# A transformer layer on one core: inverse sums sent by DMA, weight fold joined in, router turns moved

## The chip, the cores and the metric

The kernel runs on one core of a Trainium2 chip, in one launch. The metric is the device time of that launch in microseconds, smaller being better. Engines are named as the profile names them: PE (TensorE, matmuls), PEld (its weight loads), DVE (VectorE), ACT (ScalarE), POOL (GpSimd) and SP (SyncE, which here only issues DMAs).

## The reference

The input x is 16 sequences of 512 tokens with 128 features, in float32. Each passes one layer:

```python
x = x + layernorm(attention(layernorm(x)))
x = x + layernorm(moe(layernorm(x)))
```

Attention has 16 query heads and 4 key and value heads of 64. Every projection carries a low-rank part of rank 8, `x @ W.T + x @ A.T @ B.T * 2`; queries and keys are rotated (rope). The mixture of experts is computed for all tokens and all experts and then weighted:

```python
probs = softmax(xf @ router_w + router_b)
tw, ti = top_k(probs, 8); tw = tw / sum(tw)
routed = sum over 64 experts e of cw_e * (silu(xf @ W1_e + B1_e) @ W2_e + B2_e)
shared = sum over 2 wide experts of silu(xf @ W1 + B1) @ W2 + B2
```

The results are wanted at float32 accuracy. The kernel multiplies in a rounded format and gets the accuracy back by splitting each operand into a rounded part and a remainder ("hi" and "lo") and adding three products: hi by hi, hi by lo, lo by hi.

## The kernel before, in words

**Stages.** The program of each engine is written out by hand, and semaphores tie them together. A ramp folds the low-rank factors into the weights and prepares sequence 0. Then come 16 attention slots, one for each sequence, of 16 periods each. A period handles one query half of one pair of heads: two sets of transposed scores and their exponentials (PE L1325 to L1331, ACT L709), scores for the maxima of a later period (PE L1302, DVE L945), and the values' product (`attend`, PE L1343). Last come 16 batches of experts, one for each sequence, each of chunks that go up (PE L1454 to L1456), through ACT, DVE and POOL, and down (PE L1469 to L1472), the up leading the down by seven chunks.

**What a slot carries for its neighbours.** In slot b the engines prepare sequence b + 1: a projection in most periods (`prepare` and `do_job` on PE, L1279 to L1281), the rope products on DVE (`rope_products`, L915 and L921), their sum on POOL (`rotate`, L594 and L595), a turn on PE (L1286), and the split of the turned block into q_block or k_pair by ACT and DVE (`stack_lo`, L931 and L935). They also finish sequence b - 1, whose eight outputs, one for each pair of heads, lie unscaled in `o_t`.

**How sequence b - 1 is finished.** The softmax sums are gathered in PSUM (`row_sums`, L1355). In period 1 DVE inverts them (`inverse`, L949), ACT rounds the inverse (`inverse_hi`, L723) and DVE puts rounded part and remainder into one tile (`inverse_lo`, L954). For each pair PE then multiplies a 0/1 matrix `sel` with that tile (`spread_inverse`, L1370), which spreads a row of inverses over 128 partitions in the bank `ps_post`, and DVE multiplies the output with it (`scale_out`, L961):

```python
nc.vector.tensor_tensor(o_t[:, n % O_RING, :], o_t[:, n % O_RING, :],
                        spread_bank(pair, alone), ALU.mult)
```

This is done in periods 2 to 6, two pairs to a period. From period 5 on ACT rounds one pair a period (`out_hi`, L730), POOL takes the remainder (`out_low`, L626) and, a period later, PE projects it. In periods that also hold a projection of sequence b + 1 both run side by side on the two halves of the array (`project_halves`, L1407 and L1408, "joint").

**POOL in a slot.** It adds the four probability tiles of two periods: one addition in an even period (L612), two in an odd one (L616 and L619), then `out_low`, then `rotate`.

**DVE in a slot.** Its order within a period is the code of `slot` (L1123): scale_out, stack_lo, the rope products, the two maxima, scale_out again. In periods with a k/v projection the values are copied between the two rope products, and for the first such copy DVE waits for the attend of the period before (L919).

**The end of the slots and the experts.** The last slot also loads, rounds and splits the expert weights (`ahead`). The router's steps for the next sequence are woven into a batch by tables of chunk numbers, counted from the batch's start, negative ones in the batch before:

```python
ROUTER_AT = {"rstd": -15, "stats": -14, "norm0": -11, "norm1": -10, "norm2": -9, "norm3": -8, "turn": -6, "split": -5,
             "logits": -3, "shift": -2, "exp": -1, "top": 1, "match": 2, "pick": 2, "weigh": 3,
             "turn_weights": 5, "copy": 5}
Y_COPIED, Y_TURN, Y_STATS, Y_NORM, Y_SUM = 0, 3, 5, 8, 13
```

`turn` is PE's turn of x_norm (L1428), `turn_weights` that of weight_split (L1441), after which DVE copies the weights (L1043) and SP stores and spreads them by DMA (`store_rows`, `load_wides`, L524); `Y_TURN` is the turn of the expert output ye_t (L1477).

**The ramp.** PE turns and folds each tile of the q, k and v weights (L1568, L1569), ACT copies 512 columns at a time to `w_fold` (L847), DVE rounds and splits them (L1193, L1195). The output weights are folded in the same way (L1578, L1579) between the first projections and split at L1203 and L1205.

## Time and profile before

| | us |
|---|---|
| three runs | 2431.98, 2435.25, 2436.52 |
| their median | 2435.25 |
| the profiled execution, its own time | 2436.09 |
| its span in the trace | 2434.3 |
| slot 0 begins | 87.4 |
| slot 1 begins | 193.0 |
| slot 15 begins | 1744.5 |
| last sums (end of slot 15) | 1852.0 |
| first down product of the experts | 1878.7 |

How to read it: the span is the time from the first to the last instruction in the trace; 1.8 us lie around it. Slots 1 to 14 are alike, and the experts take up the last 556 us.

### The profile page before, as it was taken

How to read it: one execution, taken by the hardware profiler on the slowest of the kernel's cores; microseconds unless marked ns; L12 is line 12 of the kernel's file. 1: busy time of each engine (PE TensorE's matmuls, PEld its weight loads, DVE VectorE, ACT ScalarE, POOL GpSimd, SP SyncE). 2: the span in 40 equal slices, each digit the busy share in tenths (PEclk: the TensorE clock that was granted, in tenths of full speed). 3: DMA queues.
4: the chain of work that ended last, by engine and by line, in shares of the span. 5: the costliest groups of instructions: out<-in, count | busy, mean ns of one | idle time of the engine just before them, and what ended most of it. 6: DMA issues, size and time to landing. Idle time of an engine off the chain costs nothing.

```text
span 2434.3 us, 36445 instructions
## 1 busy us (share of the span) xinstructions
PE 2283.1 (94%) x13430; PEld 1350.4 (55%) x13430; DVE 1639.1 (67%) x2770; ACT 1282.1 (53%) x1851; POOL 1836.5 (75%) x1350
## 2 busy tenths in 40 slices
PE   7799999999999999999999999999997799999998
PEld 5445555555555555555555555555544677777776
DVE  3657666676757575666657576666676588888885
ACT  1244444444444444444444444444444587888876
POOL 2477877777787878787777878787766588888888
PEclk7899999999999999999999999999999899999999
DMA  2000000000000000000000000000103366666673
GB/s 59 5 1 10 1 14 5 10 14 1 14 1 14 1 14 1 14 14 1 14 1 14 1 14 1 14 1 10 45 12 96 97 176 182 151 154 159 173 178 100
DMA packets 100493, 108.70 MB, mean 45 GB/s; under 512 B 8358, under 2 KB 62676, under 8 KB 100188
## 3 DMA queue, kind: packets, MB, share of 16 engines
q1 hardware_dynamic: 98524, 105.01, 16.7%
q8 instruction: 108, 1.77, 0.3%
q10 hardware_dynamic: 1792, 1.36, 0.2%
q14 instruction: 69, 0.57, 0.1%
HBM read 89.57 MB, written 16.78 MB: 44 GB/s over the span
## 4 chain that ended last, share of the span: by engine, by line
PE 72%; ACT 10%; DVE 8%; POOL 5%; issue 5%; DVEq 0%; DMA 0%; POOLq 0%; SPq 0%; ACTq 0%
PE ps_out L1343 19%; ACT probs L709 9%; PE ps_pair L1302 6%; PE ps_pair L1325 6%; PE ps_prep L1286 4%; PE ps_pair L1331 4%; PE ps_pair L1327 4%; PE ps_pair L1329 4%; POOL gated_lo L634 3%; PE ps_sum L1355 3%; PE ps_post L1408 2%; DVE x_norm L888 2%; PE ps_prep L1308 2%; PE ps_post L1370 1%; PE ps_prep L1279 1%
## 5 line engine op out<-in xcount | busy, mean ns | idle before, releaser
L945 DVE TENSOR_REDUCE neg_max<-ps_pair 128x2 f32<-128x1024 f32 x512 | 609.0, 1219 | 262.4 <-PE ps_pair L1302 262.4
L709 ACT ACTIVATE probs<-ps_pair 128x1024 f32<-128x1024 f32 x512 | 501.8, 1026 | 214.6 <-PE ps_pair L1331 212.7
L1343 PE MATMUL ps_out<-probs,v_sb 128*64 128x512 f32 x2048 | 498.1, 607 | 0.0
L634 POOL TENSOR_TENSOR gated_lo<-gated,gated_hi 128x512 fp32r<-128x512 f32 x320 | 420.6, 1344 | 91.6 <-ACT gated_hi L770 77.3
L616 POOL TENSOR_TENSOR probs_sum<-probs_sum,probs 128x1024 f32<-128x1024 f32 x128 | 304.2, 2377 | 193.7 <-ACT probs L709 193.7
L612 POOL TENSOR_TENSOR probs_sum<-probs 128x1024 f32<-128x1024 f32 x128 | 304.4, 2378 | 162.5 <-ACT probs L709 162.5
L619 POOL TENSOR_TENSOR probs_sum<-probs_sum,probs 128x1024 f32<-128x1024 f32 x128 | 303.3, 2370 | 18.9 <-POOL probs_sum L616 0.9
L1302 PE MATMUL ps_pair<-k_pair,q_block 64*128 64x512 f32 x1024 | 221.1, 466 | 38.5 <-ACT probs L709 30.2
L1343 PEld LDWEIGHTS ps_out<-probs,v_sb 128*64 128x64 f32 x2048 | 124.8, 136 | 221.8 <-issue 221.6
L719 ACT ACTIVATE o_t<-ps_out 128x512 f32<-128x512 f32 x128 | 76.4, 597 | 313.2 <-PE ps_out L1343 313.2
L1325 PE MATMUL ps_pair<-q_block,k_pair 64*128 64x512 f32 x1024 | 230.7, 447 | 8.3 <-DVE neg_max L945 8.3
L1331 PE MATMUL ps_pair<-max_rows,sel_max 64*128 64x512 f32 x1024 | 203.9, 394 | 0.0
L1327 PE MATMUL ps_pair<-q_block,k_pair 64*128 64x512 f32 x1024 | 203.4, 393 | 0.0
L1329 PE MATMUL ps_pair<-q_block,k_pair 64*128 64x512 f32 x1024 | 202.7, 392 | 0.0
L770 ACT ACTIVATE gated_hi<-gated 128x512 fp32r<-128x512 f32 x320 | 200.4, 627 | 0.1
L1302 PEld LDWEIGHTS ps_pair<-k_pair,q_block 64*128 64x128 f32 x1024 | 96.0, 185 | 159.0 <-ACT probs L709 70.7
L760 ACT ACTIVATE ps_pair<-ps_pair,bias_cols 128x512 f32<-128x512 f32 x208 | 137.4, 661 | 77.1 <-PE ps_pair L1456 76.1
L626 POOL TENSOR_TENSOR o_lo<-o_t,o_hi 128x512 fp32r<-128x512 f32 x128 | 165.3, 1292 | 8.3 <-ACT o_hi L730 8.1
L696 ACT ACTIVATE q_block<-ps_prep 128x512 fp32r<-128x512 f32 x120 | 71.8, 599 | 182.8 <-PE ps_prep L1286 182.8
L915 DVE TENSOR_TENSOR rope_c<-ps_prep,cos_sb 128x256 f32<-128x256 f32 (+1 forms) x180 | 107.7, 598 | 77.0 <-PE ps_prep L1281 65.3
L961 DVE TENSOR_TENSOR o_t<-o_t,ps_post 128x512 f32<-128x512 f32 x120 | 82.4, 686 | 108.5 <-PE ps_post L1370 108.5
L1055 DVE TENSOR_TENSOR gated<-ps_pair,wide_rest 128x512 f32<-128x512 f32 x144 | 96.5, 678 | 81.5 <-ACT ps_pair L760 81.5
(215 smaller groups left out, 4609.0 us busy)
## 6 DMA issues: line engine op xcount, KB each, us to landing
wide_rest<-routing_weights SPq DMA_DIRECT2D x192, 256.0 KB, 6.8
wide_first<-routing_weights SPq DMA_DIRECT2D x64, 256.0 KB, 3.9
routing_weights<-weight_rows SPq DMA_DIRECT2D x16, 512.0 KB, 4.2
x_in<-in_L_attn_x_dram SPq DMA_DIRECT2D x16, 256.0 KB, 3.3
x_again<-in_L_attn_x_dram SPq DMA_DIRECT2D x16, 256.0 KB, 3.5
x_after_attention<-y_t SPq DMA_DIRECT2D x16, 256.0 KB, 2.4
x_in<-x_after_attention SPq DMA_DIRECT2D x16, 256.0 KB, 9.1
xe_again<-x_after_attention SPq DMA_DIRECT2D x16, 256.0 KB, 9.3
```

What stands on the lines that cost most here:

```text
L612: nc.gpsimd.tensor_tensor(total, probs[:, at, :, :], probs[:, at + 1, :, :], ALU.add).then_inc(add_done, 1)
L616: nc.gpsimd.tensor_tensor(total, total, probs[:, at, :, :], ALU.add).then_inc(half_added, 1)
L619: nc.gpsimd.tensor_tensor(total, total, probs[:, at + 1, :, :], ALU.add).then_inc(add_done, 1)
L634: nc.gpsimd.tensor_tensor(gated_lo[:, g % SPLITS, :], gated[:, g % GATED, :], gated_hi[:, g % SPLITS, :].bitcast(F32), ALU.subtract).then_ ...
L709: nc.scalar.activation(probs[:, s % 4, :, :], ps_pair[s % 2][:], ACT.Exp).then_inc(exp_done, 1)
L945: nc.vector.reduce_max(neg_max[:, group % 2, qt, pair % GP:P:HD], ps_pair[i][:], AX_X, negate=True).then_inc(max_done, 1)
L1302: last = mm(ps_pair[i][:, j, :], q[rows, qt * P:(qt + 1) * P], k[rows, pair // GP, 0, :], start=True, stop=True)
L1325: mm(ps_pair[i][:, j, :], k[rows, 0, :], q_hi[rows, :], start=True, stop=False)
L1327: mm(ps_pair[i][:, j, :], k[rows, 0, :], q_lo[rows, :], start=False, stop=False)
L1329: mm(ps_pair[i][:, j, :], k[rows, 1, :], q_hi[rows, :], start=False, stop=False)
L1331: last = mm(ps_pair[i][:, j, :], sel_max[rows, pair % GP, :], max_rows[rows, t // 4 % 2, :], start=False, stop=True)
L1343: last = mm(ps_out[HD * j:HD * j + HD, :], v_sb[b % 2][:, kt, kv * HD:(kv + 1) * HD], probs[:, s % 4, j, :], start=(kt == 0), stop=(kt == ...
```

## The change

**Inverse sums by DMA.** The constants `sel` and `low_rows`, `inverse_hi`, `inverse_lo` and `spread_inverse` go. After `inverse` SP stores the inverted sums to DRAM in eight copies (four DMAs) and loads, for each pair, a 128 x 512 tile that holds the inverse of the right row on every partition, into `inv_wide`, a ring of four in SBUF. `scale_out` reads that tile and moves from periods 2 to 6 to the end of periods 4 to 11, one pair each, behind both maxima.

**Weight fold.** PE turns the twelve weight tiles without the low-rank product and makes four wide low-rank products in other banks; ACT copies those to `w_fold`, and DVE adds the turned tiles. The third with the k and v weights comes first; the projections start when it is split, and the other two are split between the rope products. The output weights are folded in slot 0, periods 1 to 5 (`prepare_wo` on PE and DVE, `round_wo` on ACT).

**Order.** The router's turn goes from chunk -6 to -5, `turn_weights` and `copy` from 5 to 7, the turn of ye_t from 3 to 4. POOL takes the remainder between the two additions of odd periods. The values are copied between the two maxima, with a semaphore of their own. Behind the last slot four ups of the experts run ahead of the last projections, and the first wide loads and the routing rows are issued in slot 15. In slot 15 some steps for the experts come a period earlier.

```diff
-    INV_HI = 1
-    SPREAD = 2
+    INVERSE = 1
+    SCALE = 4
+    WO_RANK, WO_TURN = 1, 3
...
-    ROUTER_AT = {"rstd": -15, "stats": -14, "norm0": -11, "norm1": -10, "norm2": -9, "norm3": -8, "turn": -6, "split": -5,
+    ROUTER_AT = {"rstd": -15, "stats": -14, "norm0": -11, "norm1": -10, "norm2": -9, "norm3": -8, "turn": -5, "split": -5,
...
-                 "turn_weights": 5, "copy": 5}
+                 "turn_weights": 7, "copy": 7}
...
-    Y_COPIED, Y_TURN, Y_STATS, Y_NORM, Y_SUM = 0, 3, 5, 8, 13
+    Y_COPIED, Y_TURN, Y_STATS, Y_NORM, Y_SUM = 0, 4, 5, 8, 13
-    A_BIAS, A_BIAS_SPLIT, A_W1_SPLIT, A_W2_SPLIT = 1, 2, 3, 9
-    A_STATS, A_NORM, A_TURN, A_LOGITS, A_SHIFT, A_PICK, A_TURN_W = 10, 11, 12, 12, 13, 14, 15
+    A_BIAS, A_BIAS_SPLIT, A_W1_SPLIT, A_W2_SPLIT = 1, 2, 3, 8
+    A_STATS, A_NORM, A_TURN, A_LOGITS, A_SHIFT, A_PICK, A_TURN_W = 9, 10, 12, 12, 13, 13, 14
...
+        def store_inverse(a):
+            sp.wait_ge(inv_done, a + 1)
+            for k in range(4):
+                rows = inv_sum[32 * k:32 * k + PAIRS, :].unsqueeze(1).to_broadcast([PAIRS, COPIES, S // 2])
+                sp.dma_start(inverse_dram[a, :, k // 2, :, (k % 2) * (S // 2):(k % 2 + 1) * (S // 2)], rows).then_inc(inv_stored, 16)
+        def load_inverse(a, pair):
+            n = a * PAIRS + pair
+            if pair == 0:
+                sp.wait_ge(inv_stored, 4 * 16 * (a + 1))
+            if n >= INV_RING:
+                sp.wait_ge(scaled, n - INV_RING + 1)
+            source = inverse_dram[a, pair].rearrange("j c s -> (j c) s").unsqueeze(1).to_broadcast([2 * COPIES, HD // COPIES, S])
+            sp.dma_start(inv_wide[:, n % INV_RING, :], source).then_inc(inv_loaded[pair], 16)
...
-        def add_probs(t):
+        def add_probs(t, between=None):
...
                 nc.gpsimd.tensor_tensor(total, total, probs[:, at, :, :], ALU.add).then_inc(half_added, 1)
+                if between:
+                    out_low(*between)
                 pool.wait_ge(exp_done, 2 * t + 2)
...
-        def scale_out(a, pair, alone=False):
+        def scale_out(a, pair):
             n = a * PAIRS + pair
-            dve.wait_ge(spread_done, n + 1)
+            dve.wait_ge(inv_loaded[pair], 16 * (a + 1))
             dve.wait_ge(o_copied, n + 1)
-            nc.vector.tensor_tensor(o_t[:, n % O_RING, :], o_t[:, n % O_RING, :], spread_bank(pair, alone), ALU.mult).then_inc(scaled, 1)
+            nc.vector.tensor_tensor(o_t[:, n % O_RING, :], o_t[:, n % O_RING, :], inv_wide[:, n % INV_RING, :], ALU.mult).then_inc(scaled, 1)
...
+        def prepare_wo(r):
+            if WO_RANK < r <= WO_RANK + 2:
+                half = r - WO_RANK - 1
+                dve.wait_ge(wo_pe, half + 1)
+                dve.wait_ge(wo_loaded, 16)
+                nc.vector.tensor_tensor(wo_sum[:, half, :], ps_post[:], wo_raw[:, half, :], ALU.add).then_inc(wo_dve, 1)
+            if WO_TURN < r <= WO_TURN + 2:
+                half = r - WO_TURN - 1
+                part = slice(4 * half, 4 * half + 4)
+                dve.wait_ge(wo_act, half + 1)
+                nc.vector.tensor_tensor(wo_lo[:, part, :], ps_post[:].rearrange("p (a d) -> p a d", d=D), wo_hi[:, part, :].bitcast(F32),
+                                        ALU.subtract).then_inc(wo_dve, 1)
...
             for r in range(PERIODS):
-                if b > 0 and spread_at(r - 1, 4) is not None:
-                    scale_out(b - 1, spread_at(r - 1, 4))
...
                 if joint(b, r):
                     rope_products(c, n)
+                elif kind == "proj":
+                    copy_values(c, n)
                 if t + AHEAD < ALL:
                     maxima(2 * (t + AHEAD) + 1)
-                if b > 0 and r == INV_HI:
-                    inverse_lo(b - 1)
+                if b > 0 and SCALE <= r < SCALE + PAIRS:
+                    scale_out(b - 1, r - SCALE)
+                if b == 0:
+                    prepare_wo(r)
...
+        fold(2)
+        split_w(2)
+        fold(0)
+        fold(1)
         for n in range(PROJ + 2):
             if n < PROJ:
                 rope_products(0, n)
+                copy_values(0, n)
+            if n < 2:
+                split_w(n)
...
         pe.wait_ge(set_dve2, SET_DVE)
+        pe.wait_ge(inv_done, NB)
+        for c in range(EARLY):
+            up(Batch(0), c)
+        for pair in range(PAIRS):
+            project(a, pair)
```

Three places show what the diff doesn't. DVE in slot 1, periods 4 to 6; `neg_max` are the maxima, `o_t` is scale_out, `k_pair` stack_lo, `v_sb` the values. Before:

```order
L945 TENSOR_REDUCE neg_max<-ps_pair 128x2 x2
L961 TENSOR_TENSOR o_t<-o_t,ps_post 128x512 x2
L915 TENSOR_TENSOR rope_c<-ps_prep,cos_sb 128x512
L921 TENSOR_TENSOR rope_s<-ps_prep,sin_sb 128x512
L945 TENSOR_REDUCE neg_max<-ps_pair 128x2 x2
L961 TENSOR_TENSOR o_t<-o_t,ps_post 128x512
L935 TENSOR_TENSOR k_pair<-ps_prep,k_pair 128x4x128
L945 TENSOR_REDUCE neg_max<-ps_pair 128x2
```

With the change:

```order
L981 TENSOR_REDUCE neg_max<-ps_pair 128x2
L958 COPY v_sb<-ps_prep 128x256
L981 TENSOR_REDUCE neg_max<-ps_pair 128x2
L993 TENSOR_TENSOR o_t<-o_t,inv_wide 128x512
L947 TENSOR_TENSOR rope_c<-ps_prep,cos_sb 128x512
L949 TENSOR_TENSOR rope_s<-ps_prep,sin_sb 128x512
L981 TENSOR_REDUCE neg_max<-ps_pair 128x2 x2
L993 TENSOR_TENSOR o_t<-o_t,inv_wide 128x512
L971 TENSOR_TENSOR k_pair<-ps_prep,k_pair 128x4x128
L981 TENSOR_REDUCE neg_max<-ps_pair 128x2
```

The scale_out of the period now stands behind both maxima and directly ahead of the stack_lo of the next projection's turn, once a period, and it reads `inv_wide`.

POOL in an odd period and the even one behind it; `probs_sum` are the additions, `o_lo` the remainder, `rope_c` the rotation. Before:

```order
L616 TENSOR_TENSOR probs_sum<-probs_sum,probs 128x1024
L619 TENSOR_TENSOR probs_sum<-probs_sum,probs 128x1024
L626 TENSOR_TENSOR o_lo<-o_t,o_hi 128x512
L594 TENSOR_TENSOR rope_c<-rope_c,rope_s 128x8x32
L595 TENSOR_TENSOR rope_c<-rope_c,rope_s 128x8x32
L612 TENSOR_TENSOR probs_sum<-probs 128x1024
L626 TENSOR_TENSOR o_lo<-o_t,o_hi 128x512
```

With the change:

```order
L659 TENSOR_TENSOR probs_sum<-probs_sum,probs 128x1024
L644 TENSOR_TENSOR o_lo<-o_t,o_hi 128x512
L664 TENSOR_TENSOR probs_sum<-probs_sum,probs 128x1024
L629 TENSOR_TENSOR rope_c<-rope_c,rope_s 128x8x32
L630 TENSOR_TENSOR rope_c<-rope_c,rope_s 128x8x32
L655 TENSOR_TENSOR probs_sum<-probs 128x1024
L644 TENSOR_TENSOR o_lo<-o_t,o_hi 128x512
```

In the odd period the remainder has moved ahead of the second addition; in the even one nothing has moved.

PE in an expert batch, at the turn of weight_split; a chunk's up is three matmuls into `ps_pair` or `ps_sum`, its down three from `gated`. Before:

```order
L1469 MATMUL ps_out<-gated_hi,w_hi 128x512
L1470 MATMUL ps_out<-gated_hi,w_lo 128x512
L1472 MATMUL ps_out<-gated_lo,w_hi 128x512
L1454 MATMUL ps_pair<-xe_hi_61,w_hi 128x512
L1455 MATMUL ps_pair<-xe_lo_63,w_hi 128x512
L1456 MATMUL ps_pair<-xe_hi_61,w_lo 128x512
L1441 MATMUL ps_prep<-ident,weight_split 128x128 x4
L1469 MATMUL ps_out<-gated_hi,w_hi 128x512
```

With the change:

```order
L1544 MATMUL ps_out<-gated_hi,w_hi 128x512
L1545 MATMUL ps_out<-gated_hi,w_lo 128x512
L1547 MATMUL ps_out<-gated_lo,w_hi 128x512
L1529 MATMUL ps_sum<-xe_hi_61,w_hi 128x512
L1530 MATMUL ps_sum<-xe_lo_63,w_hi 128x512
L1531 MATMUL ps_sum<-xe_hi_61,w_lo 128x512
L1516 MATMUL ps_prep<-ident,weight_split 128x128 x4
L1544 MATMUL ps_out<-gated_hi,w_hi 128x512
```

The turn now stands behind the up of the chunk that is two further on, the one that goes to `ps_sum`.

## Rows read from the trace of the kernel before

**Rows 1.** The page, busy time by engine (share of the span, instructions).

```profile
PE 2283.1 (94%) x13430; PEld 1350.4 (55%) x13430; DVE 1639.1 (67%) x2770; ACT 1282.1 (53%) x1851; POOL 1836.5 (75%) x1350
```

**Rows 2.** Windows: from:to, length, busy time of each engine (instructions), granted clock, DMA share, GB/s.

```profile
0.00:33.01 33.01, 20.16 (x65) 13.66 (x66) 8.81 (x23) 5.43 (x10) 1.55 (x8) 0.74 0.38 109
35.73:44.60 8.87, 8.87 (x33) 6.10 (x32) 1.14 (x4) 0.00 (x0) 2.75 (x4) 0.69 0.00 0
969.02:1079.88 110.86, 108.12 (x697) 57.59 (x696) 72.66 (x105) 52.73 (x71) 86.11 (x61) 1.00 0.03 8
982.95:1010.38 27.43, 27.09 (x170) 14.55 (x170) 20.02 (x28) 12.08 (x16) 18.76 (x13) 1.00 0.00 1
102.08:127.91 25.83, 25.11 (x154) 12.69 (x154) 14.47 (x20) 11.41 (x14) 17.55 (x13) 1.00 0.00 1
1744.50:1851.96 107.46, 97.47 (x579) 47.66 (x577) 79.26 (x103) 47.17 (x65) 73.15 (x37) 0.97 0.12 32
2133.11:2166.74 33.63, 30.95 (x144) 24.66 (x142) 27.82 (x67) 27.03 (x45) 28.64 (x24) 1.00 0.65 167
```

**Rows 3.** Timeline of the ramp: start, length, engine, line, operation, [idle before <-releaser].

```profile
14.67 0.49 PE L1568 MATMUL ps_pair<-ident,w_raw 128*128 128x128 f32 x2 [1.79 <-ACT o_t L838]
...
33.01 0.80 PE L1279 MATMUL ps_pair<-wqkv_hi,xt_hi 128*128 128x512 f32 x1 [1.93 <-DVE wqkv_lo L1195]
...
72.49 1.23 DVE L1205 TENSOR_TENSOR wo_lo<-o_t,wo_hi 128x1024 fp32r<-128x1024 f32 x1
```

**Rows 4.** Timeline of slot 6, period 0, DVE and PE.

```profile
752.96 0.42 DVE L919 COPY v_sb<-ps_prep 128x256 f32<-128x256 f32 x1 [2.17 <-PE ps_out L1343]
...
754.91 0.50 PE L1325 MATMUL ps_pair<-q_block,k_pair 64*128 64x512 f32 x2 [0.48 <-DVE neg_max L945]
```

**Rows 5.** DVE's scale_out by form (xcount, busy, mean ns), then the timeline of slot 8, period 5.

```profile
L961 DVE TENSOR_TENSOR o_t<-o_t,ps_post 128x512 f32<-128x512 f32 x120 | 82.4, 686 | 108.5 <-PE ps_post L1370 108.5
...
1003.83 0.49 PE L1325 MATMUL ps_pair<-q_block,k_pair 64*128 64x512 f32 x2
...
1008.33 2.35 DVE L945 TENSOR_REDUCE neg_max<-ps_pair 128x2 f32<-128x1024 f32 x2
...
1008.71 2.37 POOL L619 TENSOR_TENSOR probs_sum<-probs_sum,probs 128x1024 f32<-128x1024 f32 x1
...
1011.04 1.30 POOL L626 TENSOR_TENSOR o_lo<-o_t,o_hi 128x512 fp32r<-128x512 f32 x1
...
1011.19 0.68 DVE L935 TENSOR_TENSOR k_pair<-ps_prep,k_pair 128x512 fp32r<-128x512 f32 x1
...
1012.49 0.47 PE L1407 MATMUL ps_prep<-wqkv_hi,xt_hi 64*128 64x512 f32 x1
```

**Rows 6.** DVE from SBUF alone: one form, and the timeline of slot 15 with POOL.

```profile
L1078 DVE TENSOR_TENSOR out_sb<-out_sb,xe_again 128x512 f32<-128x512 f32 x16 | 18.7, 1166 | 0.1
...
1756.06 2.38 POOL L619 TENSOR_TENSOR probs_sum<-probs_sum,probs 128x1024 f32<-128x1024 f32 x1
1756.42 2.31 DVE L954 SCALAR_TENSOR_TENSOR inv_split<-inv_hi,low_rows,inv_sum 128x256 fp32r<-128x256 f32 x1
```

**Rows 7.** Timeline behind the last slot, PE.

```profile
1855.45 1.34 PE L1370 MATMUL ps_pair<-inv_split,sel 128*128 128x256 f32 x6 [2.85 <-DVE inv_split L954]
```

**Rows 8.** PE's waits in the expert batches: waited for, us in total, times, longest.

```profile
PE ps_prep L1441 <- DVE weight_split L1031: 29.1, 15, 7.0
PE ps_prep L1428 <- DVE x_norm L888: 8.2, 13, 0.6
PE ps_post L1477 <- DVE ye_t L1061: 4.0, 8, 0.8
```

**Rows 9.** DMA: a timeline row of SP in a batch, and issues on the page (median us to landing).

```profile
2151.00 2.46 SPq L524 DMA_DIRECT2D wide_first<-routing_weights  x4
...
wide_first<-routing_weights SPq DMA_DIRECT2D x64, 256.0 KB, 3.9
routing_weights<-weight_rows SPq DMA_DIRECT2D x16, 512.0 KB, 4.2
```

More of the change, by code:

```diff
@@ L545, in slot @@
                 load_experts()
+            if not first:
+                inverses(b.const - 1)
+            if not left:
                 load_first_x1()
@@ L548, in slot @@
                 load_x_again(b.plus(-1))
+            if not left:
+                store_first_rows()
+            if not first:
                 store_x1(b.plus(-1))
@@ L744, in y_norm, with round_wo @@
             last.then_inc(y_normed, 1)
+        def round_wo(half):
+            act.wait_ge(wo_pe, half + 3)
+            nc.scalar.activation(wo_hi[:, 4 * half:4 * half + 4, :], ps_post[:].rearrange("p (a d) -> p a d", d=D), ACT.Copy).then_inc(wo_act, 1)
         def round_xe(c):
@@ L1139, in slot @@
                     shift_logits(Batch(0))
-                if b > 0 and spread_at(r, 1) is not None:
-                    scale_out(b - 1, spread_at(r, 1))
                 kind, c, n = job_at(t, 1)
@@ L1357, in row_sums, with project @@
             last.then_inc(sums_done, 1)
[L1359 to L1373 removed]
+        def project(a, pair):
             n = a * PAIRS + pair
[L1375 to L1377 removed]
+            if pair == 0 and a > 0:
                 pe.wait_ge(x1_done, a)
+            if n == 0:
+                pe.wait_ge(wo_dve, 4)
             pe.wait_ge(o_low, n + 1)
@@ L1415, in project_halves, with prepare_wo @@
                 last_out.then_inc(half_projected, 1)
+        def prepare_wo(r):
+            if WO_RANK <= r < WO_RANK + 2:
+                half = r - WO_RANK
+                if half:
+                    pe.wait_ge(wo_dve, half)
+                mm(ps_post[:], lora_b[:, OCH, :], oa_raw[:, half * 512:half * 512 + 512], start=True, stop=True).then_inc(wo_pe, 1)
+            if WO_TURN <= r < WO_TURN + 2:
+                half = r - WO_TURN
+                pe.wait_ge(wo_dve, half + 2)
+                for o in range(4):
+                    last = turn(ps_post[:, o * P:(o + 1) * P], wo_sum[:, half, o * P:(o + 1) * P], ident[:])
+                last.then_inc(wo_pe, 1)
         def turn_y(a):
@@ L1572, in _ @@
[L1572 to L1580 removed]
+        pe.wait_ge(b_loaded, 4 * 16)
@@ new lines, in _ @@
+        for n in FOLD_ORDER:
+            for i in range(4):
+                turn(rank_bank[n][0:RANK, i * P:(i + 1) * P], b_raw[:, 4 * n + i, :], ident[:])
+        turn(half_bank[3][0:RANK, 0:P], b_raw[:, OCH, :], ident[:]).then_inc(set_pe, 1)
+        turn_x(0)
+        for n in FOLD_ORDER:
+            if n == 2:
+                pe.wait_ge(w_loaded, 2 * 16)
+            else:
+                pe.wait_ge(wq_loaded, 16)
+            for i in range(4):
+                last = turn(turned_bank[n][:, i * P:(i + 1) * P], w_raw[:, 4 * n + i, :], ident[:])
+            last.then_inc(set_pe, 1)
@@ L1630, in tiled @@
         return np.ascontiguousarray(a.astype(np.float32).reshape(seq // P, P, HALF).transpose(1, 0, 2))
-    pairs, row = NQ // 2, np.arange(P)
-    sel = np.zeros((P, pairs, 2, P), np.float32)
-    for half in range(2):
-        for odd in range(2):
-            for pair in range(pairs):
-                first = 32 * (2 * odd + half) + pair
-                sel[[first, first + 16], pair, half, odd * HD:odd * HD + HD] = 1
+    pairs = NQ // 2
     sel_max = np.zeros((P, pairs // NKV, P), np.float32)
```

301 lines of the change are left out of this document (147 added, 154 removed).

## The prediction, as it was made before the changed kernel was run

> **What bounds the kernel now.** I read the page first. PE is busy for 2283.1 us, 94% of the span and more than any other engine, so what counts is PE's own work and the moments at which it stands [rows 1]. The same by stage, with the windows view: slot 8, which stands for slots 1 to 14, takes 110.86 us with 108.12 us of PE at full clock, and an expert batch 33.63 us with 30.95 us of PE. The ramp before the first projection holds only 20.16 us of PE in 33.01, at a mean granted clock of 0.74; slot 15 holds 97.47 in 107.46 [rows 2]. So a slot is worth what PE issues in it plus some 2.7 us of waits, and the rest of a gain must come from the ramp and from PE's waits in the expert batches.
>
> The profiled execution took 2436.1 us (span 2434.3), 0.8 above the median of the three runs, 2435.25. I sum against the profiled execution. A measurement of this kernel tells about 0.2% (4.9 us) from no change.
>
> **Ramp to slot 0: -20 us (-23 to -17).** Before, PE turned twelve weight tiles from 14.67 on with a low-rank product behind each; the first projection ran at 33.01, after 1.93 us of waiting for ACT's copy and DVE's split of the last third [rows 3]. Now the turns need no low-rank factors, run before ACT's first copies end, and only four low-rank products follow from about 14.7. For the third that the first projections read there then lie in a row: two products (0.5), the copy and the split (1.93 as before) and DVE's three additions in between (1.2, priced by 0.69 for 128x512 [rows 5] in smaller pieces). That makes 18.3, 14.7 us earlier. From there to the maxima PE also loses the Wo fold, 8.87 us [rows 2], and DVE loses wo_lo (1.23) and wo_hi, about half as long, ahead of the maxima [rows 3]: 1.8. Against this DVE now does the additions and splits of the other two thirds between the rope products, two times 1.2 + 1.1, or 4.6. 14.7 + 8.9 + 1.8 - 4.6 is 20.8; I take 20, since norm_x of batch 1 moves into the same stretch. The constants no longer loaded were in nobody's way but DVE's cast of sel, which had 5 us of idle behind it: nothing.
>
> **Slot 0: +6 (+2 to +10).** The Wo fold comes back in periods 1 to 4: on PE two 512-column products and eight turns, as many columns as four products, about 2 us; and four waits of PE for DVE or ACT, behind maxima in DVE's order. At 1 us each, somewhat less than one maximum (2.35 for two [rows 5]), that is 4.
>
> **Slots 1 to 14: -6 in all (-35 to +14).** Three parts.
>
> The spread goes: PE's two small matmuls for each pair and its turn-taking with DVE. Periods 2 to 5 take 27.43 us with it (slot 8) and 25.83 us in slot 0, which has none of it [rows 2]: -1.6.
>
> The values copy goes behind the first maximum. In period 0 DVE stands 2.17 us at it for attend with both maxima behind, and then PE stands 0.48 us at the next scores for neg_max [rows 4]. Behind the first maximum the wait is covered by that maximum (1.2). The gain lies between the 0.48 that PE stood and those 1.2, with the second scores of the pair also relieved: I take -0.95.
>
> Against this stands scale_out. What it multiplies by now comes from SBUF, and in this trace DVE operations that read only SBUF are stretched while POOL runs: out_sb + xe_again (128x512) takes 1166 ns in the mean, and the inv_split operation, half as large, 2.31 us, ending 0.3 us after the POOL addition that had started 0.36 us before it; the old scale_out with its PSUM input takes 686 ns with POOL as busy [rows 5, 6]. scale_out in its new form is in no row. By the Trainium skill, "SBUF — State Buffer", section "Who interferes with whom", a VectorE instruction with two SBUF inputs and a GpSimd instruction that reads SBUF share a port pair as an exclusive lock, held for the whole instruction, and the loser fully blocks. These rows agree.
>
> I place it in period 5 of slot 8, which began at 1003.83. DVE's maxima end at 1010.68 and L619 at 1011.08 [rows 5]. Now the remainder (1.29) runs between L616 and L619, so L619 ends near 1012.2; scale_out, held until then, ends near 1012.9 and stack_lo behind it near 1013.5, 9.6 us into the period. PE's joint projection needs that stack_lo and is issued at 1012.49 [rows 5], 8.7 us into the period, 8.2 with the last spread gone: +1.4 in period 6. Period 9 has the same form with its POOL chain 0.7 earlier: +0.7 in period 10. In even periods no second addition follows, and DVE's idle of 38 us a slot (110.86 less 72.66 [rows 2]) covers the hold: nothing. Sum: -1.6 - 0.95 + 1.4 + 0.7 = -0.45 a slot, times 14. Without any hold it is -2.5 a slot; with one more late stack_lo it is +1.
>
> That the values come by DMA costs nothing in these slots: a 512 KB store lands in 4.2 us and a 256 KB load in 3.9 [rows 9]; the sums are inverted in period 1 and first used at the end of period 4, some 20 us later, and a ring of four runs ahead of scale_out by three loads. x1's store stands behind the eight loads on SP's queue; the last of them waits for a scale_out of period 7, and x1 is ready only in the next slot.
>
> **Slot 15: +3 (-5 to +8).** Here DVE also splits the expert weights, from SBUF to SBUF under the same POOL additions, and PE waits for 10 us already [rows 2]. I charge two held scale_outs, 1.4 each.
>
> **Into the experts: +4 (+1 to +8).** Before, PE stood 2.85 us from the last sums to the spread [rows 7]. ACT's and DVE's two steps and the spread, 1.4 us in all, give way to a store and a load, 4.2 + 3.9: +6.7. Four ups, 2.7 us of PE, run meanwhile and are taken from behind: +4. PE's later wait for the first x_norm hangs on POOL's chain of gated remainders; it moves with it, and I leave it.
>
> **Experts: -33 (-41 to -14).** PE waits at three turns of each batch: for weight_split 29.1 us in 15 times, one of 7.0, so 1.58 in the usual one; for x_norm 8.2 in 13, 0.63 each; for ye_t 4.0 in 8 on one of its two banks, 0.5 each [rows 8]: 2.7 a batch. A chunk of six matmuls is 1.37 us. The three turns go back by two, one and one chunks, 2.7, 1.4 and 1.4 us, each more than its wait. What is late next: the copy of the weights moves back with turn_weights, so they are stored about 1.5 us later. Today the first wide load is issued at 2151.00, lands 3.9 us later [rows 9] and is first used some 3 us after that. The copy comes 1.5 later and the use 2.7 sooner, so it is late by about 1.4; DVE catches up in three chunks, and I charge 0.35 a batch. That makes -2.3 in 14 batches and -1 in the others.
>
> **Sum:** 2436.1 - 20 + 6 - 6 + 3 + 4 - 33 = 2390. Its own range, the bounds not all at one end, is 2372 to 2412.
>
> **Rivals.**
> *No hold.* scale_out slips in between POOL's instructions. For it: DVE is idle for 38 us in a slot, and L1078's mean includes short ones. Against it: in period 5 POOL goes from one instruction to the next without a gap. Slots give -2.5 each, -35 instead of -6: 2361. Chance 0.18.
> *The wide loads take the stall's place.* DMA is busy at 0.65 in a batch [rows 2], and a wide that lands late stops DVE, then ACT, POOL and the down matmuls. A batch gains 1.0 and not 2.3: 2408. Chance 0.17.
> *Slower: the remainder pushes the second addition, and DVE with it.* The held scale_out stands ahead of stack_lo and of the next maxima. If its hold of up to 2.4 us reaches PE's scores too in two of the four odd periods, a slot pays 2.4 + 2.4 + 1.4 + 0.7 against the 2.55 that it gains, +4.4; 14 x 4.4 = 61 in place of -6 gives 2457. It decides from +2.9 a slot on, where it eats the other terms' -40. For it: stack_lo ends only 0.6 us ahead of the joint projection today. Against: DVE's idle. Chance 0.12.
> *Nothing measurable.* The batches turn out bound by POOL, busy 28.64 of 33.63 us [rows 2], and the transition takes the ramp's gain. Chance 0.03.
>
> **How the numbers follow.** The forecast has 0.50, the rivals 0.18, 0.17, 0.12 and 0.03. The predicted time is the likeliest case's, 2390. The range takes in "no hold" and the late wides with their spread, 2355 to 2422, and leaves out the slower rival and the fourth. Faster by over 0.2%: 0.50 + 0.18 + 0.17, less 0.01 for a case between: 0.84; within 0.2%: 0.04; slower: 0.12.
>
> **What would show it.** The first projection near 18 and slot 0 starting near 67 (87.4 before). Slots 1 to 14 near 110.4 each, a wait of the joint projection for stack_lo in period 6, and a mean of scale_out well over 0.7 us. The waits for weight_split, x_norm and ye_t gone from PE's list, and batches of 31.3 us. It is wrong if scale_out stays at 0.69, if slots grow by over 3 us, or if batches stay above 33.

## The result, and the profile after

The changed kernel takes 2400.45 us in the median of four runs (2397.0 to 2401.56), the kernel before 2434.54 beside it: a ratio of 0.9858, 95% interval 0.9841 to 0.9875. The forecast was 2390. So it is faster, by 34 us and not by 46, and the time lies in the stated range. The profiled execution has a span of 2399.8 us against 2434.3. The page, engines and then the chain of work that ended last by engine:

```profile
PE 2226.7 (93%) x13126; PEld 1312.1 (55%) x13126; DVE 1718.0 (72%) x2762; ACT 1270.6 (53%) x1835; POOL 1877.9 (78%) x1350
...
PE 62%; DVE 16%; ACT 8%; issue 7%; POOL 6%; DVEq 0%; DMA 0%; SPq 0%; POOLq 0%; ACTq 0%
```

PE has lost 56 us of busy time [rows 1], and the chain of work that ended last now runs over DVE for 16% of the span, against 8% on the page of before. By stage, with the windows view (slot 0; slot 8; its periods 2 to 5; slot 15; from the last sums to the first down product; an expert batch):

```profile
63.51:172.24 108.73, 103.18 (x609) 52.48 (x609) 64.21 (x88) 46.03 (x57) 73.91 (x50) 0.98 0.01 3
939.21:1048.77 109.56, 105.43 (x681) 55.83 (x680) 77.42 (x104) 52.02 (x70) 88.90 (x61) 1.00 0.12 30
952.05:977.88 25.83, 25.12 (x154) 12.68 (x153) 15.79 (x21) 11.88 (x15) 18.46 (x14) 1.00 0.22 58
1705.55:1816.71 111.16, 94.96 (x563) 45.99 (x562) 84.91 (x102) 47.54 (x65) 75.54 (x37) 0.97 0.25 67
1816.71:1848.29 31.58, 21.53 (x58) 13.02 (x58) 14.17 (x13) 11.12 (x18) 10.80 (x8) 0.62 0.58 139
2070.51:2103.75 33.24, 30.87 (x143) 24.76 (x142) 27.73 (x67) 27.00 (x45) 28.59 (x24) 1.00 0.59 156
```

Slot 8 answers to 110.86 us, periods 2 to 5 to 27.43 and are now as long as in slot 0, and the batch answers to 33.63 [rows 2]. The boundaries of the stages give the whole account, in us:

| stage | before | after | difference | forecast |
|---|---|---|---|---|
| ramp, to slot 0 | 87.4 | 63.5 | -23.9 | -20 |
| slot 0 | 105.6 | 108.7 | +3.1 | +6 |
| slots 1 to 14 | 1551.5 | 1533.3 | -18.2 | -6 |
| slot 15, to the last sums | 107.5 | 111.2 | +3.7 | +3 |
| into the experts | 26.8 | 31.6 | +4.8 | +4 |
| experts | 555.6 | 551.5 | -4.1 | -33 |
| span | 2434.3 | 2399.8 | -34.5 | -46 |

Four terms lie within 4 us of their forecast, slots 1 to 14 gave three times theirs, and the experts gave an eighth of theirs.

**Attention.** scale_out by line over the whole trace (count, busy, mean ns), then the timeline of slot 8, period 5:

```profile
L993 DVE TENSOR_TENSOR o_t<-o_t,inv_wide 128x512 f32<-128x512 f32 x128 | 174.1, 1360 | 5.1 <-DMA inv_wide<-inverse_sums 5.0
```

```profile
976.00 2.35 DVE L981 TENSOR_REDUCE neg_max<-ps_pair 128x2 f32<-128x1024 f32 x2
...
976.44 1.28 POOL L644 TENSOR_TENSOR o_lo<-o_t,o_hi 128x512 fp32r<-128x512 f32 x1
...
977.67 2.40 POOL L664 TENSOR_TENSOR probs_sum<-probs_sum,probs 128x1024 f32<-128x1024 f32 x1
...
978.27 2.35 DVE L993 TENSOR_TENSOR o_t<-o_t,inv_wide 128x512 f32<-128x512 f32 x1
...
980.02 1.18 POOL L629 TENSOR_TENSOR rope_c<-rope_c,rope_s 128x256 f32<-128x256 f32 x1
980.54 0.68 DVE L971 TENSOR_TENSOR k_pair<-ps_prep,k_pair 128x512 fp32r<-128x512 f32 x1
...
981.28 0.50 PE L1469 MATMUL ps_prep<-wqkv_hi,xt_hi 64*128 64x512 f32 x1 [1.27 <-DVE k_pair L971]
```

The mean of scale_out has gone from 686 to 1360 ns. The instruction at 978.27 takes 2.35 us: L664, which now starts behind the 1.28 us of the remainder, ends at 980.07, and only then does the multiplication get on. stack_lo (L971) follows at 980.54, and PE's joint projection (L1469) has waited 1.27 us for it. That is what the prediction had placed there, with 1.4. The hold also works the other way: POOL's L629 takes 1.18 us at 980.02, where it overlaps scale_out, and L630 behind it 0.74. The Trainium skill ("SBUF — State Buffer", "Who interferes with whom") calls the port pair that VectorE shares with GpSimd an exclusive lock, and says that the order of issue decides who blocks. The trace agrees: scale_out, issued 0.6 us behind L664, is the one held there (2.35 us), and L629, issued behind scale_out, is held in its turn (1.18 us).

**Experts.** Two of PE's waits over the whole trace (us in total, times, longest), and then its waits in the 13 batches that carry the router's full program:

```profile
PE ps_prep L1469 <- DVE k_pair L971: 17.8, 14, 1.3
...
PE ps_prep L1516 <- DVE weight_split L1076: 8.3, 2, 7.0
```

```profile
PE ps_prep L1503 <- DVE x_norm L920: 14.7, 13, 1.1
PE ps_prep L1510 <- DVE xe_lo L1037: 10.2, 13, 0.8
PE ps_post L1547 <- POOL gated_lo L671: 3.4, 7, 0.5
PE ps_out L1547 <- POOL gated_lo L671: 2.9, 6, 0.5
```

The wait for weight_split is down from 29.1 us in 15 times to 8.3 in 2, and that for ye_t (4.0 us on one bank before) to 0.8, once. But the wait for x_norm has grown, from 8.2 us in 13 times [rows 8] to 14.7, or from 0.63 to 1.13 each. A wait for xe_lo, 0.78 each, is new, and one for the gated remainder, 0.48 a batch. That is 2.4 us a batch where the prediction counted 2.7 before: PE's waits moved to later places in its order. For x_norm the size can be estimated: the waits for weight_split and ye_t, 1.6 + 0.5 us, are gone, so PE comes 2.1 us sooner, and its turn went back by 1.4 only; that leaves 0.7 more to wait, and 0.5 more was measured.

Of the steady batch, three views. The chain that ended last, pieces between the exponentials and the turn of x_norm:

```profile
2042.40 0.03 DVE gated L1100
...
2056.17 1.36 DVE out_sb L920 x4
2057.53 4.99 DVE x_norm L920 x4
...
2062.57 0.66 PE ps_prep L1503 x4
```

the timeline around the next batch's x_norm:

```profile
2091.00 4.75 DVE L920 TENSOR_SCALAR x_norm<-x_in,mean_var,rstd 128x128 f32<-128x128 f32 x4
...
2092.03 2.45 SPq L544 DMA_DIRECT2D wide_first<-routing_weights  x4
...
2095.68 0.68 DVE L1100 TENSOR_TENSOR gated<-ps_pair,wide_first 128x512 f32<-128x512 f32 x1
```

and DVE's timeline in the trace of before, from its first product behind the exponentials to x_norm:

```profile
2104.62 0.69 DVE L1055 TENSOR_TENSOR gated<-ps_pair,wide_rest 128x512 f32<-128x512 f32 x1 [2.86 <-ACT ps_pair L760]
...
2119.64 4.88 DVE L888 TENSOR_SCALAR x_norm<-x_in,mean_var,rstd 128x128 f32<-128x128 f32 x4
```

From 2042.40 the chain stays on DVE until x_norm ends at 2062.53, 20.1 us without a wait for another engine. In the trace of before the same DVE stretch took 19.9 us (2104.62 to 2124.52), with PE's waits beside it. PE's turns went back, but DVE's order between the exponentials and x_norm did not get shorter. Two more things stand out. x_norm, four operations of 128x128 that read SBUF, takes 4.75 us, while out_sb, the same operation from PSUM, takes 1.36. And the first wide load, issued at 2092.03 with a median of 4.0 us to landing, is used at 2095.68, 3.65 us later and without a wait, so it lands only just in time; before, 7.1 us lay between issue and first use (2151.00 [rows 9] and 2158.07).

One batch confirms the size of what was expected. Batch 14, the last but one, still turns and copies weights, but there is no later batch whose x_norm, logits and exponentials it would have to take in; it went from 31.10 to 28.67 us, -2.4, and takes 31.1 again in turns_back (below). The 13 batches with the router's full program, 1 to 13, went from 33.63 to 33.24. Batch 0 grew from 52.5 to 56.0; in turns_back it still takes 55.2, so most of that does not come from the turns.

### The profile page after: what moved, and what is told of

Read it like the earlier page. It is cut to its first block, busy times and chain, and to the rows that moved or that the text cites. A ratio compares the mean times of both kernels' runs of the same rounds, so it can differ in the third digit from the quotient of the medians.

```text
span 2399.8 us, 36045 instructions
## 1 busy us (share of the span) xinstructions
PE 2226.7 (93%) x13126; PEld 1312.1 (55%) x13126; DVE 1718.0 (72%) x2762; ACT 1270.6 (53%) x1835; POOL 1877.9 (78%) x1350
## 3 DMA queue, kind: packets, MB, share of 16 engines
q10 hardware_dynamic: 1792, 1.36, 0.2%
## 4 chain that ended last, share of the span: by engine, by line
PE 62%; DVE 16%; ACT 8%; issue 7%; POOL 6%; DVEq 0%; DMA 0%; SPq 0%; POOLq 0%; ACTq 0%
PE ps_out L1416 17%; ACT probs L747 8%; PE ps_pair L1375 6%; PE ps_pair L1398 5%; POOL gated_lo L671 5%; PE ps_prep L1359 4%; PE ps_pair L1404 3%; PE ps_pair L1400 3%; PE ps_pair L1402 3%; DVE neg_max L981 3%; PE ps_sum L1428 3%; DVE o_t L993 3%; PE ps_post L1470 2%; PE ps_prep L1352 2%; DVE x_norm L920 2%
## 5 line engine op out<-in xcount | busy, mean ns | idle before, releaser
L659 POOL TENSOR_TENSOR probs_sum<-probs_sum,probs 128x1024 f32<-128x1024 f32 x128 | 304.5, 2379 | 173.2 <-ACT probs L747 173.2
L664 POOL TENSOR_TENSOR probs_sum<-probs_sum,probs 128x1024 f32<-128x1024 f32 x128 | 319.1, 2493 | 9.7
L808 ACT ACTIVATE gated_hi<-gated 128x512 fp32r<-128x512 f32 x320 | 200.8, 628 | 27.3 <-DVE gated L1100 26.8
L993 DVE TENSOR_TENSOR o_t<-o_t,inv_wide 128x512 f32<-128x512 f32 x128 | 174.1, 1360 | 5.1 <-DMA inv_wide<-inverse_sums 5.0
```

The source lines that it names most:

```text
L659: nc.gpsimd.tensor_tensor(total, total, probs[:, at, :, :], ALU.add).then_inc(half_added, 1)
L664: nc.gpsimd.tensor_tensor(total, total, probs[:, at + 1, :, :], ALU.add).then_inc(add_done, 1)
```

## The experiments

Each is an edit of the changed kernel unless it says otherwise. Slots and batches are read from the traces of the profiled executions; a time without an interval is of a single run.

**The turns back.** `ROUTER_AT` and `Y_TURN` as before the change.

```diff
-    ROUTER_AT = {"rstd": -15, "stats": -14, "norm0": -11, "norm1": -10, "norm2": -9, "norm3": -8, "turn": -5, "split": -5,
+    ROUTER_AT = {"rstd": -15, "stats": -14, "norm0": -11, "norm1": -10, "norm2": -9, "norm3": -8, "turn": -6, "split": -5,
...
-                 "turn_weights": 7, "copy": 7}
+                 "turn_weights": 5, "copy": 5}
...
-    Y_COPIED, Y_TURN, Y_STATS, Y_NORM, Y_SUM = 0, 4, 5, 8, 13
+    Y_COPIED, Y_TURN, Y_STATS, Y_NORM, Y_SUM = 0, 3, 5, 8, 13
```

> The changed kernel with the router's turns back where they were (turn of x_norm at -6, turn_weights and copy at 5, turn of ye_t at 3), all else as changed. The prediction's step: PE's three waits add up, so a batch goes from 33.24 back to some 35.5 and the kernel to 2433. My theory now: the loop of DVE's chain (20.1 us from the exponentials to the end of x_norm in both traces) and the router's way behind it sets the batch, and PE's waits stood beside it; then a batch takes 33.63 as before, +0.4 each, and the kernel 2406. Rival, a batch bound by POOL (28.6 us busy and 4.4 us idle behind the exponentials): also 33.2 to 33.6, so this run tells both only from the prediction.

2409.01 us, ratio 0.9889 (0.9872 to 0.9905). PE's waits in the expert batches:

```profile
PE ps_prep L1516 <- DVE weight_split L1076: 22.2, 14, 1.6
PE ps_prep L1503 <- DVE x_norm L920: 8.1, 13, 0.6
```

These waits are back, 1.6 us at each weight_split, and the batch takes 33.65 us. Moving three turns took them away, put others of nearly the same length in their place, and gave 0.4. The prediction's sum of the waits falls here.

**A quarter of the normalisation.** Three of four normalisations of x in a batch are left out.

```diff
-            one = normalise(2, x_norm, x_in, t)
-            if t == TT - 1:
-                one.then_inc(norm_dve, 1)
+            if t == 0:
+                normalise(2, x_norm, x_in, t).then_inc(norm_dve, 1)
```

> The changed kernel with three of the four normalisations of x in each expert batch left out (the tiles keep older values), which takes about 3.6 us of held DVE time ahead of PE's turn of x_norm. DVE's chain: the loop is 3.6 us shorter, a batch falls to what PE issues, 31.0 to 31.5, and the kernel to about 2373. POOL as the bound: its work is the same, so a batch stays between 33.0 and 33.3 and the kernel within 5 us of 2400.

2411.79 us, ratio 0.9903 (0.9874 to 0.9931), slower than the changed kernel. Batches take 32.3 to 36.4 us, 34.0 in the mean. Neither expectation held. DVE in a batch:

```profile
2087.74 1.35 DVE L920 TENSOR_SCALAR x_norm<-x_in,mean_var,rstd 128x128 f32<-128x128 f32 x1
2092.17 0.69 DVE L1099 TENSOR_TENSOR gated<-ps_pair,wide_first 128x512 f32<-128x512 f32 x1 [3.08 <-DMA wide_first<-routing_weights]
```

x_norm takes 1.35 us, and then DVE waits 3.08 us for the first wide load. It stands there for 2.9 to 3.5 us in each of the batches 1 to 13, and PE then waits for xe_lo, 24.5 us in 13 times. Behind the first wall (a way through the loop that by itself sets the batch's length) stood a second, the rival "the wide loads take the stall's place".

**The output's normalisation later.**

```diff
-    Y_COPIED, Y_TURN, Y_STATS, Y_NORM, Y_SUM = 0, 4, 5, 8, 13
+    Y_COPIED, Y_TURN, Y_STATS, Y_NORM, Y_SUM = 0, 4, 5, 13, 13
```

> The changed kernel with the output's normalisation (out_sb, 1.36 us of DVE) at chunk 13 and no longer at 8, so that x_norm stands ahead of it; nothing is left out. DVE's chain: x_norm ends up to 1.36 us sooner and a batch takes 31.9 to 32.6, the kernel 2382 to 2392; rstd, which is ready 1.5 us ahead of x_norm, lets nearly all of it through. POOL as the bound: 33.2, the kernel 2400. If the output's normalisation is itself waited for at its new place: 33.5 or more.

2454.69 us, ratio 1.007 (1.0049 to 1.0092), batches of 37.55 us. DVE and PE:

```profile
2076.93 0.69 DVE L1100 TENSOR_TENSOR gated<-ps_pair,wide_first 128x512 f32<-128x512 f32 x1 [0.56 <-DMA wide_first<-routing_weights]
...
2077.54 1.36 DVE L920 TENSOR_SCALAR out_sb<-ps_out,mean_var,rstd 128x128 f32<-128x128 f32 x4
...
2078.93 1.65 DVE L1123 TENSOR_TENSOR out_sb<-out_sb,xe_again 128x512 f32<-128x512 f32 x1
...
2082.31 0.67 DVE L1037 TENSOR_TENSOR xe_lo<-ps_prep,xe_hi 128x512 fp32r<-128x512 f32 x1
...
2083.13 1.09 PE L1510 MATMUL ps_prep<-router_sb,xe_t 128*128 128x64 f32 x4 [3.27 <-DVE xe_lo L1037]
```

x_norm came first as intended, but it only ran up against the load (0.56 us of waiting). The 1.36 us of out_sb and the sum (L1123) behind it now lie between the landing and xe_lo, and PE's logits wait 3.27 us. The path from the landing over the split of x, the logits and the exponentials to the next batch's weights is a loop; I had reckoned with one side of it only.

**Wide loads that need not wait.** They read batch 0's rows.

```diff
-            sp.wait_ge(rows_stored, 16 * (c.const + 1))
...
-                sp.dma_start(wide(k), wide_source(c, k)).then_inc(wide_loaded[k], 16)
+                sp.dma_start(wide(k), wide_source(Batch(0), k)).then_inc(wide_loaded[k], 16)
```

> The changed kernel with every wide load taken from the routing rows of batch 0, without waiting for its own batch's store (the experts' weights are then those of batch 0: that part of the computation is changed). In the changed kernel x_norm ends at the same moment as the first wide load lands (2095.7), so either could hold the batch. If x_norm's chain on DVE alone holds it: a batch stays at 33.2, the kernel at 2400. If the wide loads alone hold it: 31 to 32, the kernel near 2375. If the loads, now spread out earlier, collide with something else: above 33.3.

2400.84 us, ratio 0.9857 (0.9843 to 0.9872), batches of 33.26: no change. DVE's way to x_norm is by itself enough to hold the batch there.

**Both.** The two edits together.

> The same with three of four normalisations of x left out as well. If x_norm's held DVE time and the wide loads are the two walls that stand side by side, and only the two, then with both gone a batch falls to PE's own pace, 31.0 to 31.6, and the kernel to 2367 to 2378, though neither alone brought it there. If POOL (28.6 us busy and its idle behind the exponentials) is the bound: 33.0 or more. quarter_norm alone gave 32.3 to 34.9.

2380.38 us, ratio 0.9776 (0.976 to 0.9793), batches of 32.01. Neither edit alone gave anything, both give 1.2 us. The floor of 31.0 that was expected is not reached; PE still waits 0.9 us at the logits.

**No table loads.** On top of both, Silu in the place of Exp for the routing probabilities.

```diff
-            nc.scalar.activation(expo[:], logits[:], ACT.Exp).then_inc(route_exp, 1)
+            nc.scalar.activation(expo[:], logits[:], ACT.Silu).then_inc(route_exp, 1)
```

> wides_of_first_quarter (a batch takes 32.01 there) with Silu in place of Exp for the routing probabilities, so that ACT loads no tables in a batch (two loads of 1.28 us; the probabilities are other numbers). If ACT's stop is the next wall: a batch falls by 0.5 to 1.3, to PE's own pace of 30.9 to 31.5. If it is not: 32.0.

2358.56 us, one run, and batches of 30.33, the same to 0.02 us in all 13, below the 30.9 to 31.5 that was expected. One of them by the windows view:

```profile
2051.00:2081.33 30.33, 30.32 (x143) 24.90 (x143) 24.13 (x65) 24.88 (x42) 28.85 (x25) 1.00 0.75 183
```

PE is busy for 30.32 of 30.33 us: now its own work is the bound. In a trace with the tables (act_norm_copy6, below) ACT's stop reads:

```profile
2030.88 1.28 ACT L822 ACT_TABLE_LOAD   x1
2032.17 0.42 ACT L822 ACTIVATE expo<-logits 128x256 f32<-128x256 f32 x1
2032.60 1.28 ACT L800 ACT_TABLE_LOAD   x1
2033.90 0.66 ACT L800 ACTIVATE ps_pair<-ps_pair,bias_cols 128x512 f32<-128x512 f32 x1
```

3.0 us from the load for Exp to the first Silu. With both walls gone, leaving the two loads out is worth 1.7 us a batch. POOL, which has the same work here, was therefore not what held a batch at 33.2 or at 32.0.

**scale_out behind stack_lo.**

```diff
                 if kind == "x" and t > 0:
                     x_lo(c)
+                if b > 0 and SCALE < r <= SCALE + PAIRS:
+                    scale_out(b - 1, r - 1 - SCALE)
...
-                if b > 0 and SCALE <= r < SCALE + PAIRS:
-                    scale_out(b - 1, r - SCALE)
```

> The changed kernel with scale_out behind the stack_lo of the next period and no longer ahead of it. The hold theory: period 6 loses its wait of 1.27 us and period 10 its 0.37, slots 1 to 14 take 108.1 to 108.5 and not 109.56, the kernel 2380 to 2386. If it is not the held scale_out but the later POOL chain that makes k_pair late: slots stay at 109.5. If the hold is only moved to the first maximum of the next period: slots at 109.5 or more, with waits for neg_max.

2378.78 us, ratio 0.9765 (0.9751 to 0.978), 1 us below the expected span of times. Slots take 108.11 us, period 6 is 7.39 and period 10 7.38, where the changed kernel had 8.47 and 7.77. The joint projection's waits for k_pair and q_block are gone from PE's list. DVE in slot 8, period 6:

```profile
968.59 0.69 DVE L971 TENSOR_TENSOR k_pair<-ps_prep,k_pair 128x512 fp32r<-128x512 f32 x1 [0.26 <-ACT k_pair L739]
969.20 1.40 DVE L993 TENSOR_TENSOR o_t<-o_t,inv_wide 128x512 f32<-128x512 f32 x1
```

stack_lo runs first, and scale_out is still held, 1.40 us, but nothing waits behind it. So the hold cost 1.45 us a slot, where the prediction had 2.1.

**The remainder behind both additions**, in that kernel.

```diff
-                add_probs(t, between=low)
-                if low and t % 2 == 0:
+                add_probs(t)
+                if low:
                     out_low(*low)
```

> scale_behind_stack with the remainder again behind both additions in odd periods. The hold theory: with scale_out off the path the place of the remainder matters only to the joint projection, which needs o_lo 8.2 us into the period: it would end at 8.5 or later, so slots 1 to 14 take 108.1 to 109.0. If the place between the additions is what the change's gain rests on: over 109.5.

2378.39 us, one run; slots of 108.30, period 6 at 7.58. The place of the remainder is worth 0.2 us a slot.

**The values copy back** between the rope products.

```diff
             nc.vector.tensor_tensor(rope_c[r][:, 0:width].rearrange("p (h i) -> p h i", i=HALF), src, cs, ALU.mult)
+            copy_values(c, n)
...
-                elif kind == "proj":
-                    copy_values(c, n)
```

> The changed kernel with the values copied between the two rope products again, where they stood. The prediction's term: period 0 and 1 get back 0.95 us, slots 1 to 14 take 110.5 and not 109.56, with PE waits for neg_max of about 0.5. If something else in period 0 gave the gain (the spread's place, the copies of other periods): 109.6 to 110.0.

2418.67 us, one run; slots of 110.7, 1.1 more, period 0 at 7.60 and period 1 at 6.34 as in the kernel before. PE waits for the maxima in 14 slots again:

```profile
PE ps_pair L1396 <- DVE neg_max L982: 6.7, 14, 0.5
```

**Normalisation on ACT.** scale_behind_stack, x normalised by ACT from batch 2 on, and the weights' turn and copy at chunk 6.

```diff
+            act.wait_ge(x_shifted, c.const - 1)
...
+            for t in range(TT):
+                last = nc.scalar.activation(x_norm[:, t, :], x_in[:, t, :], ACT.Identity, bias=x_shift[:, t:t + 1], scale=rstd[:, 2, t:t + 1])
+            last.then_inc(norm_dve, 1)
```

> scale_behind_stack with two things more: x is normalised by ACT (four activations with scale and shift, about 1.5 us) and DVE only makes the shift, from batch 2 on; turn_weights and the copy of the weights at chunk 6. Two walls, x_norm's held time on DVE and the first wide load: the first is some 3.4 us shorter, the second comes 1.4 us sooner, so a batch takes 31.9 to 32.6 (32.01 with both walls away), the kernel 2361 to 2370. If ACT becomes the bound by the 1.5 us that it gets (27 of 33 us busy before, with the stop for the exponentials): 33.2 or more. If PE's wait for weight_split comes back in full with chunk 6: 33.2 or more, with 1.6 us of that wait.

2423.52 us, ratio 0.9956 (0.9943 to 0.9968), batches of 35.9 to 37.5. The same with chunk 7:

> The same with turn_weights and the copy at chunk 7, where the change put them. Two walls: the wide load is then the only one, and DVE reaches the next batch's first product about 3 us before the load lands, as in quarter_norm: waits of DVE for wide_first of 2 to 3 us and a batch of 33.0 to 34.9, slower than act_norm_copy6 by 1 to 2 us a batch. If the copy's place does not matter: the same as act_norm_copy6 within 0.2 us a batch.

2421.16 us, ratio 0.9946 (0.9931 to 0.9961), batches of 35.9 to 37.5 too. The copy's place did not matter, and neither the 31.9 to 32.6 us of the one nor the 33.0 to 34.9 of the other came. DVE and ACT in act_norm_copy6:

```profile
2049.62 1.26 DVE L1043 SCALAR_TENSOR_TENSOR x_shift<-mean_var,rstd 128x4 f32<-128x4 f32 x1
...
2050.92 1.65 ACT L817 ACTIVATE x_norm<-x_in,x_shift,rstd 128x128 f32<-128x128 f32 x4 [1.32 <-DVE x_shift L1043]
...
2055.33 0.69 DVE L1119 TENSOR_TENSOR gated<-ps_pair,wide_first 128x512 f32<-128x512 f32 x1 [4.44 <-ACT ps_pair L800]
```

DVE's shift, 128x4 from SBUF, is held for 1.26 us; ACT stands in its own order until it is there, then works for 1.65 us; and the first product of the next batch waits 4.44 us for ACT's Silu, while the wide load, issued at 2050.04, had landed by about 2054. PE waits for xe_lo, 28.0 us in 12 times. I read this as the held time having moved to an engine with other work queued behind it; no run tests that reading.

**Two pieces in place of four.** scale_behind_stack, x normalised on DVE by a subtraction and a multiplication of 128x512, weights' turn and copy at chunk 6.

```diff
+                nc.vector.tensor_tensor(x_norm[:], x_in[:], mean, ALU.subtract).then_inc(x_centred, 1)
...
+                nc.vector.tensor_tensor(x_norm[:], x_norm[:], scale, ALU.mult).then_inc(norm_dve, 1)
```

> scale_behind_stack with x normalised on DVE by two operations of 128x512 in place of four of 128x128, and turn_weights and copy at chunk 6. If each operation that reads only SBUF waits for the end of one POOL instruction (1.3 us at most here), two pieces take 2 x (0.7 + up to 1.3) = 1.4 to 4.0 us and not 4.75, and a batch 32.3 to 33.1, the kernel 2366 to 2377. If the hold goes by the amount of data: two passes of 512 cost more than one of 512 did in four pieces, 5 us or over, and a batch 33.3 or more.

2373.95 us, ratio 0.9751 (0.9737 to 0.9764): the lowest time of a version with the whole computation. Batches take 32.52 to 33.05 us. The two operations in 100 us of the expert stage (count, busy, mean ns):

```profile
L1037 DVE TENSOR_TENSOR x_norm<-x_norm,rstd 128x512 f32<-128x512 f32 x4 | 6.7, 1668 | 0.1
...
L1033 DVE TENSOR_TENSOR x_norm<-x_in,mean_var 128x512 f32<-128x512 f32 x4 | 2.7, 680 | 0.0
```

Two passes over all the data take 0.68 + 1.67 us, one pass in four pieces took 4.75. The subtraction starts just as an instruction of POOL ends and is not held (0.68 us in 12 of 13 batches); the multiplication behind it is held once. So the hold goes by instructions, not by elements: four instructions meet up to four of POOL's, two meet one. PE's wait for weight_split is 0.9 us at chunk 6.

## Why the prediction held, and where it failed

**The ramp** came out as worked out: the first projection at 18.09 where 18.3 was forecast.

```profile
18.09 0.77 PE L1352 MATMUL ps_pair<-wqkv_hi,xt_hi 128*128 128x512 f32 x1 [0.93 <-DVE wqkv_lo L1254]
```

Slot 0 began 3.9 us sooner than the sum had it. The term that was off is the charge of 4.6 us for DVE: part of the additions and splits of the other two thirds ran while DVE would have waited for PE and POOL (read from the trace, not tested by a run). **Slot 0** has two waits for maxima, 1.31 and 0.26 us (before, one of 1.59), and two for the Wo fold, 0.29 and 0.78; 4 us for four waits was too much.

**Slots 1 to 14.** The spread is read from the periods, the copy and the hold are each shown by a run: -1.6 for the spread in periods 2 to 5 (27.43 to 25.83, not tested by a run), -1.08 for the values copy where 0.95 was forecast (values_back gives 1.1), +1.07 in period 6 and +0.37 in period 10 for the held scale_out where 1.4 and 0.7 were forecast. The sum is -1.3 and not -0.45 a slot. The chain in period 5 is where it was placed: L664 ends 8.3 us into the period (8.4 worked out), stack_lo 9.5 (9.6), and PE waits 1.27 (1.4); but of that wait PE made up 0.2 within the period, and period 10 paid half of its 0.7. The terms of the hold were over-sized by 0.66 together. The rival without a hold is refuted by scale_out's 1360 ns and by scale_behind_stack; the slower rival by periods 7 to 9, which are as long as before.

**Slot 15 and the transition** came within 1 us, but not by the terms as they were priced. In slot 15 no run tests the two held scale_outs, and PE's largest waits there are others, 3.7 us for ACT's probabilities, 3.4 for maxima and 3.3 for xe_lo. In the transition I priced the DMA's way at 4.2 + 3.9: from the end of the inverse at 1819.2 to the first scale_out at 1828.3 it took 9.1. And the prediction took the four ups at 2.7 us, PE's pace at full clock. PE in the transition, and by the windows view the four ups, the last projections, and the same stage before:

```profile
1819.28 0.76 PE L1529 MATMUL ps_pair<-xe_hi,w_hi 128*128 128x512 f32 x1 [1.93 <-issue]
...
1831.34 0.77 PE L1439 MATMUL ps_post<-o_hi,wo_hi 128*128 128x512 f32 x1 [6.61 <-POOL o_lo L644]
```

```profile
1819.28:1824.74 5.46, 5.45 (x12) 3.76 (x12) 1.75 (x3) 3.14 (x4) 0.00 (x0) 0.50 0.35 48
1831.34:1845.79 14.45, 12.93 (x25) 6.96 (x26) 7.93 (x6) 3.78 (x6) 9.24 (x7) 0.50 0.54 130
1851.96:1878.73 26.77, 17.81 (x73) 12.54 (x74) 12.21 (x24) 12.13 (x22) 12.65 (x11) 0.87 0.74 197
```

PE stood for 2.4 us ahead of the last sums, 1.9 ahead of the ups and 6.6 behind them, and both stretches ran at a granted clock of 0.50, the lower of the two levels (1.2 GHz); the ups took 5.46 us. The whole stage has 0.62 where it had 0.87 before. What this cost was not separated, so that +4.8 came out near +4 is in part luck.

**The experts** are the step that failed: "2.7 a batch", PE's waits added up as time to be gained, with 0.35 taken off for the wide loads. It gave 0.39. The waits were real, but of the three only those for weight_split and ye_t went; the one for x_norm grew from 0.63 to 1.13 us and two new ones came, 2.4 us a batch in all. The reason is that beside them two other ways were nearly as long: DVE's chain from the exponentials to x_norm, and the weights' way through DRAM to the first wide load. turns_back shows that moving the turns was worth 0.4. wides_of_first shows that x_norm's way alone holds a batch at 33.26, quarter_norm that with this way shortened DVE stands at the load, in batches of 32.3 to 36.4, and the run with both edits that these two were the walls. The prediction had named its own sign here, "if batches stay above 33", and they did. The rival "the wide loads take the stall's place" named one of them, with a chance of 0.17; its 1.0 a batch was still too much, as x_norm's wall stood in front. The prediction applied the hold to scale_out alone and never asked how long x_norm, which also reads only SBUF, is held, though x_norm took 4.88 us in the trace of before and lies on DVE's way to the very turn that was to come sooner.

**The total** is nearer than its parts. The experts missed by 29 us and fell outside their own range (-41 to -14), while the ramp, slot 0 and slots 1 to 14 together gave 19 more than forecast. That 2400.45 lies between 2372 and 2412 is therefore in part luck.

**Still open.** Why batches with a quarter of the normalisation are longer than those with all of it (34.0 in the mean and 33.24) and vary between 32.3 and 36.4: the wait for the load varies by 0.6 us only, and no run here says why. Nor is it shown why batch 0 grew by 3.5 us. What of the two_piece_norm gain is the chunk 6 and what the two pieces was not separated either.

## What to carry to other kernels

A wait of the busiest engine is worth only its distance to the next longest way through the same loop. Before it is counted as a gain, follow the engine that ended it back for a whole period, here DVE in its own order from the exponentials to x_norm, and compare the two lengths.

An operation whose inputs move from PSUM to SBUF should stand where nothing waits behind it in its engine's order: the same scale_out cost 1.45 us a slot ahead of stack_lo and nothing behind it.

When two walls are nearly equal, taking away either one shows nothing; take both away in one run.
